# Rotary attention opening: separate buffers for the first rotations, head rows written once, V in two halves among the rotations

**Trace summary.** How to read it: one execution, slowest core, us unless ns; L and a number is a source line. 1 busy time by engine, 2 the same in 40 slices (tenths; PEclk the granted TensorE clock), 3 DMA queues, 4 the chain that set the end, 5 groups by cost and what they waited for, 6 DMA issues and landing times.

```text
span 1292.7 us, 19493 instructions
## 1 busy us (share of the span) xinstructions
PE 1132.4 (88%) x7164; PEld 912.6 (71%) x7164; DVE 698.0 (54%) x1156; ACT 568.4 (44%) x1032; POOL 660.7 (51%) x453
## 2 busy tenths in 40 slices
PE   3799889999699999955786789989879988999997
PEld 3577668888577887845775667767657766888886
DVE  4565633323558878888775656554545664333223
ACT  4367543333443444322222457743336754333333
POOL 1577224666425354344776567414266722666664
PEclk8899989999889999977888899989989999999999
DMA  3740013343201011010000451021073002333332
GB/s 110 194 117 2 26 36 102 109 106 110 90 21 65 33 33 45 1 37 0 1 1 1 139 163 26 2 94 41 17 205 105 2 26 55 110 107 108 106 109 78
DMA packets 42025, 88.32 MB, mean 68 GB/s; under 512 B 6976, under 2 KB 14144, under 8 KB 41696
## 3 DMA queue, kind: packets, MB, share of 16 engines
q1 hardware_dynamic: 41952, 87.33, 23.4%
HBM read 73.55 MB, written 13.76 MB: 68 GB/s over the span
## 4 chain that ended last, share of the span: by engine, by line
PE 72%; DVE 15%; POOL 5%; ACT 4%; issue 3%; DMA 0%; POOLq 0%; SPq 0%; DVEq 0%; ACTq 0%
PE PS L368 17%; PE PS L370 16%; PE PS L369 16%; PE PS L1126 7%; PE PS L1139 4%; PE PS L1109 4%; PE PS L1391 2%; PE PS L1147 2%; PE PS L1117 2%; POOL AR L535 1%; POOL AF L520 1%; PE PS L1364 1%; DVE AF L337 1%; DVE AF L1734 1%; DVE st L1476 1%
## 5 line engine op out<-in xcount | busy, mean ns | idle before, releaser
L368 PE MATMUL PS<-h_hi_t,AR 128*128 128x512 f32 x560 | 225.0, 402 | 15.7 <-ACT AF L764 8.9
L369 PE MATMUL PS<-h_lo_t,AR 128*128 128x512 f32 x560 | 222.3, 397 | 0.0
L370 PE MATMUL PS<-h_hi_t,AR 128*128 128x512 f32 x560 | 222.1, 397 | 0.0
L571 POOL TENSOR_TENSOR AR<-AF,AR 128x256 fp32r<-128x256 f32 (+1 forms) x122 | 128.3, 1052 | 182.3 <-ACT AR L836 148.2
L1728 DVE TENSOR_TENSOR AF<-AF,PS 128x512 f32<-128x512 f32 x98 | 67.4, 688 | 269.3 <-ACT AF L851 269.1
L535 POOL TENSOR_TENSOR AR<-AF,col 96x1024 fp32r<-96x1024 f32 x96 | 184.4, 1922 | 54.3 <-PE PS L1126 54.2
L578 POOL TENSOR_TENSOR AF<-AF 128x512 f32<-128x512 f32 x78 | 129.8, 1665 | 133.1 <-DVE AF L1728 133.1
L851 ACT ACTIVATE AF<-PS 128x512 f32<-128x512 f32 x106 | 63.4, 598 | 255.1 <-PE PS L370 255.0
L1591 DVE TENSOR_REDUCE AF<-PS 128x8 f32<-128x1024 f32 x96 | 117.5, 1224 | 90.8 <-PE PS L1109 90.8
L368 PEld LDWEIGHTS PS<-h_hi_t,AR 128*128 128x128 f32 x560 | 107.6, 192 | 42.4 <-ACT AF L764 10.4
L368 PE MATMUL PS<-AR 128*128 128x512 f32 x308 | 128.4, 417 | 7.5 <-POOL AR L571 4.9
(11 more groups left out here) (214 smaller groups left out, 2076.5 us busy)
## 6 DMA issues: line engine op xcount, KB each, us to landing
AF<-in_ffn_w SPq DMA_DIRECT2D x53, 256.0 KB, 4.0
AF<-cw_tab SPq DMA_DIRECT2D x52, 256.0 KB, 4.0
turned<-AF SPq DMA_DIRECT2D x24, 512.0 KB, 4.8
AF<-turned SPq DMA_DIRECT2D x36, 256.0 KB, 4.4
AR<-turned SPq DMA_DIRECT2D x36, 256.0 KB, 4.5
AF<-in_ffn_w SPq DMA_DIRECT2D x53, 128.0 KB, 2.0
AF<-in_gqa_w SPq DMA_DIRECT2D x8, 640.0 KB, 4.9
AF<-in_ffn_w SPq DMA_DIRECT2D x8, 384.0 KB, 3.1
```

What stands on the lines that cost most here:

```text
L368: pe.matmul(dst, wh, mh, start=start and i == 0, stop=False)
L369: pe.matmul(dst, wh, ml, start=False, stop=False)
L370: last = pe.matmul(dst, wl, mh, start=False, stop=stop and i == len(sides) - 1)
L571: pool.tensor_tensor(w_lo_t[:, s, part], src, f32(w_hi_t[:, s, part]), ALU.subtract).then_inc(lo, 1)
```

**Starting point.**

- time, median of 3 runs: 1293.79 us
- profiled execution, its own time / its span: 1294.52 us / 1292.7 us
- mean granted TensorE clock, share of full speed: 0.947
- TensorE matmul busy: 1132.4 us (88%)
- VectorE busy: 698.0 us (54%)
- GpSimd busy: 660.7 us (51%)
- ScalarE busy: 568.4 us (44%)
- chain that ended last: TensorE / VectorE / GpSimd / ScalarE: 72% / 15% / 5% / 4%

**Task.**

```python
def _L0_xattn_ref(x, ctx, pos_map, ctx_pos_map, Wq, Wkv, Wout, bout):   # 32 heads of 8
    q = (x @ Wq).reshape(b, n, N_HEADS, HEAD_DIM)
    k, v = jnp.split(ctx @ Wkv, 2, axis=-1)
    ...
    q = apply_axial_rope(q, pos_map)
    k = apply_axial_rope(k, ctx_pos_map)
    logits = jnp.einsum('bqhd,bkhd->bhqk', q, k) * scale
    w = jax.nn.softmax(logits, axis=-1)
    attn = jnp.einsum('bhqk,bkhd->bqhd', w, v)
    return attn.reshape(b, n, N_HEADS * HEAD_DIM) @ Wout + bout
...
x = x + _L0_xattn_ref(_layernorm(x, axis=-1), ctx_1024, ...)
x = x + _L0_ffn_ref(_layernorm(x, axis=-1), ...)
```

**Change tried.** It makes seven edits in the code of a rotary layer.

- The sums of rotations 0 and 1 get a buffer of their own instead of sharing that of the probabilities (`pT`), and ScalarE no longer waits for all low parts of K ahead of the loop.
- The rows that pick a head in the four mask slots (`own_heads`) are written all four in the first layer, one in the second, none in the third, instead of four in each, in two pairs.
- The second half is normalised earlier: `norm(1)` and `normed_lo(1)` on VectorE, `normed(p, 1)` and `normed_hi(1)` on ScalarE, `ln_back(p, [1])` on TensorE.
- V is computed in two halves, ahead of and behind rotation 5, each with its own signal, and moved out by halves.
- ScalarE's copies `rot_hi` of rotations 4 and 5 move behind V's evictions into units 1 and 2 of the loop; those of 6 and 7 from units 3 and 5 to 4 and 6, and VectorE's `rot_rest` of these from units 4 and 6 to 5 and 7.
- Rotation 6 moves ahead of the loop, rotation 7 from unit 2 to unit 1.
- On GpSimd masks 2 and 3 move ahead of the low parts of rotations 4 and 5, and the sums of 6 and 7 stand behind masks 4 and 5.

```diff
+OWN_SLOTS = [range(4), [0], []]
+OWN_MADE = [4, 5, 5]
...
-        f(FSZ - 8 * FW - 2048 - 12 * T - RW)
+        rot_first = f(2048)
+        f(FSZ - 8 * FW - 4096 - 12 * T - RW)
...
-        rot_ab = [pT.rearrange("p v h t -> p (v h t)").rearrange("p (s a t) -> p s a t", s=2, a=2),
+        rot_ab = [rot_first.rearrange("p (s a t) -> p s a t", s=2, a=2),
                   f(2048).rearrange("p (s a t) -> p s a t", s=2, a=2)]
...
                 masked(UNITS * a)
                 masked(UNITS * a + 1)
                 add(4)
+                masked(UNITS * a + 2)
                 rest(4)
-                masked(UNITS * a + 2)
                 add(5)
+                masked(UNITS * a + 3)
                 rest(5)
-                for i in range(3, UNITS):
+                for i in range(4, UNITS):
                     masked(UNITS * a + i)
-                    if i in (3, 5):
-                        add(6 + i // 5)
+                    if i in (4, 5):
+                        add(2 + i)
...
                 root(0)
-                own_heads(0)
-                own_heads(1)
+                for n in OWN_SLOTS[a]:
+                    own_heads(n)
                 if p == 0:
                     act.wait_ge(rw_in, 32)
...
                 rot_hi(1)
                 root(1)
                 act.activation(exp_seed[:], col[:, 6:7], ACT.Exp)
-                own_heads(2)
-                own_heads(3)
+                normed(p, 1)
                 rot_hi(2)
-                normed(p, 1)
+                normed_hi(1)
                 rot_hi(3)
-                normed_hi(1)
-                rot_hi(4)
-                rot_hi(5)
-                act.wait_ge(v_mm, a + 1)
                 for n in range(4):
+                    act.wait_ge(v_mm, 2 * a + 1 + n // 2)
                     act.activation(v_heads[:, 2 * n:2 * n + 2, :, 0:8].rearrange("p b h d -> p (b h) d"),
...
-                act.wait_ge(rp_klo, 4 * (a + 1))
...
-                    if i in (3, 5):
-                        rot_hi(6 + i // 5)
+                    if i in (1, 2, 4, 6):
+                        rot_hi(4 + (1, 2, 4, 6).index(i))
...
                     if t == 6:
-                        pe.wait_ge(v_ev, 4 * (a + 1))
+                        pe.wait_ge(v_ev, 4 * a + 3)
...
                 rotate(2)
                 rotate(3)
+                ln_back(p, [1])
                 rotate(4)
+
+                def values(u):
+                    wv = w(1536, D)
+                    for b in range(4 * u, 4 * u + 4):
+                        c = slice(b * S, b * S + S)
+                        mm = product(pe, PS[:, 4 + b // 2, (b % 2) * D:(b % 2) * D + D],
+                                     [(ctx_hi[:, c], ctx_lo[:, c], *wv)])
+                    mm.then_inc(v_mm, 1)
+
+                values(0)
                 rotate(5)
-                ln_back(p, [1])
                 pe.wait_ge(h_lo, 2 * p + 2)
-                wv = w(1536, D)
-                for b in range(B):
-                    c = slice(b * S, b * S + S)
-                    mm = product(pe, PS[:, 4 + b // 2, (b % 2) * D:(b % 2) * D + D],
-                                 [(ctx_hi[:, c], ctx_lo[:, c], *wv)])
-                mm.then_inc(v_mm, 1)
+                values(1)
+                rotate(6)
...
-                        pe.wait_ge(k_one, 4 * (a + 1))
+                        pe.wait_ge(k_one, OWN_MADE[a])
...
-                    if i in (0, 2):
-                        rotate(6 + i // 2)
+                    if i == 1:
+                        rotate(7)
...
                 rot_mul(2)
+                norm(1)
                 rot_rest(2)
                 rot_mul(3)
-                norm(1)
+                normed_lo(1)
                 rot_rest(3)
                 rot_mul(4)
-                normed_lo(1)
                 rot_mul(5)
...
-                    if i in (4, 6):
-                        rot_rest(4 + i // 2)
+                    if i in (5, 7):
+                        rot_rest(6 + i // 7)
```

**After the run.** Run time stayed within half a per cent, up by 0.43%.

The changed kernel takes 1298.36 us (median of six runs, 1295.38 to 1303.72) against 1293.76 us before; the ratio is 1.0043, with a 95% interval of 1.0027 to 1.0058. It is slower, by 0.4%. The six runs of before lie within 3 us of each other, those after within 8.4 us. The profiled execution took 1295.38 us (span 1293.6 us, mean granted clock 0.945), so its trace shows the fastest of the six.

A forecast was written before the change was run, and what follows sets the result against it. The prediction took TensorE around the three attention openings to be held by a chain through GpSimd and ScalarE; gains of 4 + 4 + 2 = 10 us gave 1283.5 us, between 1278 and 1289.5.

The forecast's parts named there:

- the sum: Over the three rotary layers: gains of 4, 4 and 2 us, 10 us in all; no term for rotation 7 slowing.
- V would start earlier: Second opening: V starts before the second half's normalisation is complete, its second half ending near 739 instead of 743 us.
- its evictions would leave the chain but for one: Second opening: V's evictions no longer stand behind copies of rotations 4 and 5; the one rotation 6 needs ends near 739.7.
- rotation 6 would run at the higher clock and end near 742.5 us: Second opening: rotation 6 takes 12 x 0.23 = 2.8 us, ending near 742.5 instead of 751 us.
- some 2.5 us given back: After the opening: about 2.5 us lost, as score 0 and its row maxima are no longer hidden under the wait.
- another 1.5 to 2 us go back: Attention loop: GpSimd's low part of rotation 4 waits for a copy, holding up masks 3 to 5; loses 1.5 to 2 us.
- The rival named: Rotations 6 and 7 at the lower clock: 4.8 us per layer, 14.4 us in all, 1298 us; slower given 0.06.
- head rows written ahead of the weight copy: First layer, ScalarE: all four rows precede the weight copy, a pair costing 1.99 us; 2 us lost, about 2 us gain remains.
- the 4 us forecast: Later two rotary layers: about 4 us gained in each, after both amounts that go back.

**Why the prediction was wrong.**

Forecast was a gain of 10 us, 1283.5 us (the sum gives 1283.8); the kernel became 4.6 us slower. The main cause is the place of two ScalarE copies. The copies of rotations 4 and 5 moved behind the exponentials of the loop's first two units, GpSimd runs its program in order and stood 7.8 and 1.9 us at the low parts that need them, and its masks from that for unit 4 on came late. With only these copies put back ahead of the loop the changed kernel took 1291.3 us, where it took 1302.2 us on the same chip without; with the same move made in the kernel before, and only what it needs beside it, that kernel took 1315.5 instead of 1295.6 us. In the second rotary layer the price stands by itself. VectorE's row maximum n is the reduction of the scores of unit n, and row maximum 2 came 38.3 us after the layer's first statistics with the copies in the loop and with them put back. From there to row maximum 7 it took 16.0 and 13.0 us, and the whole layers differ by the same 3.0 us.

- Right: that V would start earlier, that its evictions would leave the chain but for one, and that rotation 6 would run at the higher clock and end near 742.5 us. It ended at 742.33 us, with matmuls of 0.23 us.
- Near: some 2.5 us given back because score 0 and its row maxima are no longer hidden. In the second layer 3.0 us passed from the end of rotation 6 to score 1, which followed at once in the kernel before.
- Wrong: "another 1.5 to 2 us go back" in a layer because the low part of rotation 4 waits for a copy inside the loop and holds up masks 3 to 5. From row maximum 2 to 7 the three layers of the first trace took 15.9, 16.0 and 16.9 us, and all nine layers of the three runs with the copies back took 13.0, so the term was 2.9, 3.0 and 3.9 us, and 8.0 us in the first layer of a second trace, where the clock fell. The step took the wrong wait. That for the copy of rotation 4, 7.8 us long, held up mask 3 and the sum of rotation 5, and neither came too late: row maximum 3 stood 2.35 us behind row maximum 2, as with the copies back, and the sum was done at 753.18 us, 3.2 us before ScalarE came to copy it. What cost was the second wait, 1.9 us, for the copy of rotation 5, which the step left out. That copy stands behind unit 1, and so behind rotation 7; GpSimd came out of the wait at 757 us, and then had one low part, three masks and two sums in series, 9.3 us on the chain, before score 6 could start at 766.35 us.
- Wrong too: the sum left rotation 7 as it was, 2.8 us at the higher level in the kernel before. After the waits for the first row maxima, TensorE's matmuls of the transposed scores and of much of rotation 7 ran at the lower of its two levels (0.43 us a matmul of 512 columns): rotation 7 took 4.1, 4.0 and 5.2 us in the three layers. This is a loss of its own. With idle matmuls in that wait row maximum 2 came 1.0, 2.8 and 4.8 us earlier, and row maxima 2 to 7 still took 16.0 us in the two layers where the granted clock stayed at 1.00 among them, 19.6 us in the one where it fell to 0.73.
- The rival named, rotations 6 and 7 both at the lower clock and 1298 us, met the time but not the cause: rotation 6 ran at the higher level throughout, rotation 7 in part at the lower.
- Right: head rows written ahead of the weight copy cost the first layer something. All four took 3.89 us on the chain instead of the 1.99 of two. Of the 2 us forecast some 1 us is shown: with the copies back and the rows in pairs again the first layer took 120.0 us instead of 121.0.
- Not foreseen: the clock behind a late mask. A unit that waits for its mask leaves TensorE idle, and in some executions the clock falls there: in one trace the first loop ran at a granted clock of 0.70 between 64 and 90 us, and that layer took 128.1 us; in another, at 1.00, it took 121.9. The median of the six runs lies 3 us above the execution that was traced first; whether this alone makes the spread is open.

With the copies ahead of the loop, the router weights' copy in front of them and the head rows in pairs, the kernel took 1284.7 us, 0.9927 of before. That this is near the 1283.5 us forecast is luck. With the copies back the later two layers gained 4.3 and 4.4 us, about the 4 us forecast; but the forecast had 6 us there before it took off the price of the late masks, which this kernel doesn't pay, and it took off 2 us for head rows that are in pairs here. Rotation 7 at the lower level, longer by 1.2 us and more, is part of what is missing; the rest is open. And in the trace of this kernel the three rotary layers are 10.3 us shorter than before, but 3.0 us more come from the second attention layer, which none of the edits touches (203.9 instead of 206.8 us, with a granted clock of 1.00 instead of 0.93 between 375 and 400 us), while other stretches took 2.4 us more.

**What to carry to other kernels.**

When a step is moved off one engine's path, follow every engine that consumes it, in that engine's program order: two copies of 0.63 us placed behind the first results of a loop stopped GpSimd for 7.8 and 1.9 us, and with it all the masks queued behind. The longest wait need not be the one that costs: here it was the short second one. Count a backlog as a sum in series from the moment its last release comes, not from the first, and give each release the time of what now stands ahead of it. A stretch where TensorE waits in short steps can cost twice, by the wait and by the lower clock behind it: five units took 16 us here at the higher level, and 21 us in an execution where the clock fell. And compare two kernels at a mark by which both have done the same work, and stretch by stretch: a layer that no edit touched differed by 3 us between two runs.

**What the runs showed of the hardware.**

A VectorE copy of eight elements a partition took from 0.16 to 4.34 us. The line casts the mask (128 x 8) from bytes to fp32. Its row in the run of the kernel before with the two copies in the loop, where GpSimd had been idle since 50.6 us:

```profile
56.92 0.16 DVE L1584 CAST mcol<-mcol 128x8 f32<-128x8 uint8 x1
```

In the changed kernel with the two copies back ahead of the loop and the router weights' copy in front of them, VectorE's row, and then GpSimd's rows over the same time:

```profile
52.76 4.33 DVE L1593 CAST mcol<-mcol 128x8 f32<-128x8 uint8 x1
```

```profile
52.70 1.90 POOL L538 TENSOR_TENSOR AR<-AF,col 96x1024 fp32r<-96x1024 f32 x1
54.56 1.27 POOL L528 TENSOR_TENSOR AF<-AF 128x512 fp32r<-128x512 f32 x1
55.79 1.27 POOL L523 TENSOR_TENSOR AF<-AF 128x512 f32<-128x512 f32 x1
57.01 1.91 POOL L538 TENSOR_TENSOR AR<-AF,col 96x1024 fp32r<-96x1024 f32 x1
```

The cast ends at 57.09 us, as the third of three GpSimd instructions in a row ends (57.06 us). The first row maxima wait for this cast, so part of the later start of the first loop is its doing; no run took it away. The Trainium skill, on the page "SBUF — State Buffer", section "Who interferes with whom", says that casts on VectorE can take the port pair shared with GpSimd and that whoever comes first keeps it for the whole instruction while the other is blocked. The trace agrees that the cast is held, for 4.33 us, beside a GpSimd instruction that started 0.06 us ahead of it; that the port is what held it is not shown by itself. The page speaks of one instruction; here the cast was held until the third of three in a row had ended.

TensorE's clock fell to its lower level behind short waits: in the second rotary layer of the changed kernel TensorE stood idle for 0.93 us ahead of score 0, 1.41 us ahead of score 1 and 0.46 us ahead of the transposed scores, the granted clock was 0.75 from 740 to 750 us, and matmuls of 512 columns took 0.43 us in the first half of rotation 7, against 0.23 us in rotation 6 ahead of the waits. These are the levels of 1.2 and 2.4 GHz. The same wait didn't always do it: one of 1.74 us ahead of score 4 left the clock at 1.00, and one of 1.75 us at the same place in another layer and execution was followed by units at the lower level. The Trainium skill, on the page "TensorE: Matmul & The Clock Gate", Part 1, gives 1.2 GHz for the array when cold and 2.4 GHz when warm. The two matmul times here agree with it, the shorter one to some 8%: as an estimate from the page's figures, 512 columns are 0.427 and 0.213 us, measured 0.43 and 0.23 us.
